# One-hots over the lanes shared between VectorE and GpSimd in a mixture-of-experts placing loop

## The diff under test

In each group the one-hots over the lanes of the tiles 1, 3, 5 and 7 are made by GpSimd and no longer by VectorE. GpSimd does this after its power function `fall`, waits for the places (`PLACED`), and for the same `s_table` as VectorE from the third group on. It signals a group's four one-hots with `s_aside`, and TensorE waits for that as well as for `s_cells`.

```diff
+    s_aside = st.sem("lanes_aside")
+    OTHERS = (1, 3, 5, 7)
...
+            p.wait_ge(s_chain, PLACED)
+            for n in range(GROUPS_T * TOPK):
+                if n >= 2:
+                    p.wait_ge(s_table, n - 1)
+                for k in OTHERS:
+                    j = n * GT + k
+                    last = p.tensor_scalar(lanes[:, n % 2, k, :], r.laneb[:], lo[:, j:j + 1], None, ALU.is_equal)
+                last.then_inc(s_aside, 1)
...
             for n in range(GROUPS_T * TOPK):
+                pe.wait_ge(s_aside, n + 1)
                 pe.wait_ge(s_cells, n + 1)
...
                 for k in range(GT):
                     j = n * GT + k
-                    v.tensor_scalar(lanes[:, n % 2, k, :], r.laneb[:], lo[:, j:j + 1], None, ALU.is_equal)
+                    if k not in OTHERS:
+                        v.tensor_scalar(lanes[:, n % 2, k, :], r.laneb[:], lo[:, j:j + 1], None, ALU.is_equal)
                     last = v.tensor_scalar(cells[:, n % 2, k, 0:SLOTS], r.slotb[:], hi[:, j:j + 1], float(j + 1), ALU.is_equal, ALU.mult)
```

## What the kernel has to compute

```python
probs = jax.nn.softmax(x @ gate_w.T, axis=-1)      # layer 1
w, idx = jax.lax.top_k(probs, 2)
w = w / jnp.sum(w, axis=-1, keepdims=True)
combine = jnp.zeros((T, E)).at[jnp.arange(T)[:, None], idx].add(w)
...
acc = acc + ce[:, None] * (jax.nn.silu(g) * u @ dn.T)   # for each expert
...
return (shared + selected).reshape(B, S, D)        # layer 2 adds a shared expert
```

## Where the time went without the edit

| | us |
|---|---|
| time, median of 3 runs | 3755.76 (3753.72 to 3757.83) |
| profiled execution, its own time | 3759.6 |
| its span | 3757.8 |
| TensorE matmul busy | 3150.6 (84%) |
| VectorE busy | 2525.3 (67%) |
| ScalarE busy | 1992.2 (53%) |
| GpSimd busy | 1128.5 (30%) |

### Its profile

How to read it: one execution, slowest core, us unless ns; L and a number is a source line. 1 busy time by engine, 2 the same in 40 slices (tenths; PEclk the granted TensorE clock), 3 DMA queues, 4 the chain that set the end, 5 groups by cost and what they waited for, 6 DMA issues and landing times. The chain is left out here.

```text
span 3757.8 us, 61674 instructions
## 1 busy us (share of the span) xinstructions
PE 3150.6 (84%) x20415; PEld 1975.6 (53%) x20415; DVE 2525.3 (67%) x7057; ACT 1992.2 (53%) x2981; POOL 1128.5 (30%) x1154
## 2 busy tenths in 40 slices
PE   4759999786659967999999599687678885999899
PEld 2533333344548842222222488566666674887687
DVE  8888997676974468999995744543585345666565
ACT  1238988663214446999999144322332234663464
POOL 3355550112425631001010266246432651001000
PEclk8879999997959988999999599799888997999899
DMA  1034430000021131000000411411201113000100
GB/s 55 1 124 130 129 127 13 1 1 23 1 116 41 43 111 54 24 22 26 20 20 2 168 43 43 139 29 44 73 23 61 44 39 113 1 1 1 65 9 12
DMA packets 87167, 187.18 MB, mean 50 GB/s; under 512 B 23168, under 2 KB 41408, under 8 KB 83792
## 3 DMA queue, kind: packets, MB, share of 16 engines
q1 hardware_dynamic: 60048, 117.66, 9.3%
q0 software_dynamic: 26816, 65.58, 5.7%
HBM read 121.23 MB, written 61.34 MB: 49 GB/s over the span
## 5 line engine op out<-in xcount | busy, mean ns | idle before, releaser
L2473 ACT ACTIVATE core_pr<-core_two 128x1024 f32<-128x1024 f32 (+3 forms) x896 | 787.6, 935 | 49.9 <-PE core_two L2440 46.1
L2509 DVE TENSOR_REDUCE core_mx<-core_one 128x1 f32<-128x512 f32 x778 | 491.7, 684 | 21.6 <-PE core_one L2392 14.3
L2452 PE MATMUL core_ps_o<-core_pr,core_vals 128*32 128x512 f32 (+3 forms) x3584 | 434.6, 560 | 1.8 <-ACT core_oT L2484 1.5
L2392 PE MATMUL core_one<-arena,queries 64*128 64x512 bf16 (+3 forms) x1472 | 375.8, 363 | 28.2 <-PEq L62 18.4
L2440 PE MATMUL core_two<-queries,arena 64*128 64x512 bf16 (+3 forms) x1792 | 342.4, 360 | 9.4 <-ACT core_pr L2473 6.8
L2392 PEld LDWEIGHTS core_one<-arena,queries 64*128 64x128 bf16 x1472 | 113.1, 94 | 296.4 <-DVE core_mx L2509 131.8
L2326 POOL COPY core_vals<-arena 128x288 f32<-128x288 f32 x32 | 14.7, 459 | 689.0 <-PE core_ps_o L2452 689.0
L2503 DVE CUSTOM_DVE_ANT_0 core_junk<-core_one,core_over 128x512 bf16<-128x512 f32 (+4 forms) x334 | 202.2, 644 | 25.7 <-PE core_one L2392 21.0
L2440 PEld LDWEIGHTS core_two<-queries,arena 64*128 64x128 bf16 x1792 | 94.5, 94 | 201.9 <-ACT core_pr L2473 145.6
L2479 ACT ACTIVATE core_over<-core_two 128x1024 f32<-128x1024 f32 (+4 forms) x167 | 159.8, 958 | 56.7 <-PE core_two L2415 47.1
L413 POOL DMA_INDIRECT expert_out<-arena,moe_first_dest_index x142 | 139.5, 982 | 148.4 <-ACT arena L588 129.3
(11 more groups left out here) (612 smaller groups left out, 8117.4 us busy)
## 6 DMA issues: line engine op xcount, KB each, us to landing
arena<-expert_out SPq DMA_DIRECT2D x64, 256.0 KB, 3.5
expert_rows<-arena SPq DMA_DIRECT2D x13, 512.0 KB, 12.6
core_w_raw<-in_m_up POOLq DMA_DIRECT2D x25, 256.0 KB, 3.4
m_hi<-core_w_hi POOLq DMA_DIRECT2D x25, 256.0 KB, 2.4
m_lo<-core_w_lo POOLq DMA_DIRECT2D x25, 256.0 KB, 3.0
q_parts<-qkv_parts SPq DMA_DIRECT2D x16, 384.0 KB, 2.6
k_parts<-qkv_parts SPq DMA_DIRECT2D x16, 384.0 KB, 3.3
queries<-q_parts SPq DMA_DIRECT2D x64, 96.0 KB
```

What stands on the lines that cost most here:

```text
L2392: pe.matmul(one[bank[e]][:, 0:width], q_sb[rows, hq, pair, qt * P:(qt + 1) * P], k_sb[rows, hq, pair, kc * CW:kc * CW + width], start=True ...
L2452: mm = pe.matmul(ps_o[h * 32:(h + 1) * 32, off:CW], vals[:, hq % 2, j, h, :], pr[:, (n * N2 + k) % KEPT, h // 2, h % 2, off:CW], start=(j ...
L2473: a.activation(pr[:, step % KEPT, i, :, off:CW], two[spot[e] % 2][:, :, off:CW], ACT.Exp, scale=HD ** -0.5).then_inc(s_wide, 1)
L2509: v.tensor_reduce(at, scores, AX.X, ALU.max).then_inc(s_read, 1)
```

## Expected

VectorE was taken to bound the placing loop; taking turns with GpSimd would add 0.5 to 1.3 us a group, times 32 groups 18 to 43 us. The middle, 30 us slower, gave 3786 us, range 3738 to 3808.

## Timing with the edit

New time over old: 0.9972, so close to no change.

The changed kernel took 3748.28 us (median of 18 runs, 3735.39 to 3754.71), against 3755.72 us before (18 runs). The ratio is 0.9972, 95% interval 0.9963 to 0.9981: faster by 0.28%, which is 10.5 us of 3755.7 (7 to 14 us by the interval). The two medians themselves lie 7.4 us apart, inside that interval, so the size of the gain is known to a few microseconds only.

A forecast was written before the change was run, and what follows sets the result against it.

The forecast's parts named there:

- VectorE sets the pace of the loop: Placing loop: a group of eight tiles takes 2.89 us, 2.61 us of it VectorE's sixteen small one-hots, about 0.16 us each.
- all 32 groups lie on the path: Placing loop: 8 groups in each of four sparse stages, and the gathers wait for the loop's end.
- if the two engines must take turns: Placing loop: VectorE and GpSimd exclude each other in SBUF, a group costs 3.4 to 4.2 us, 18 to 43 us slower.
- turns for the whole operation: Placing loop: each whole GpSimd one-hot excludes VectorE, so a group costs 2.24 + 2.0 = 4.2 us.
- turns for GpSimd's columns alone: Placing loop: only GpSimd's columns exclude VectorE, so a group costs 2.24 + 4 x 0.3 = 3.4 us.
- the time of free overlap: Whole kernel: 3739 us if GpSimd's one-hots in the placing loop hide beside VectorE's; chance of faster 0.27.
- The prediction's other case: Placing loop: GpSimd's 2.0 us a group stay under VectorE's 2.24 us, kernel 3739 us; chance of faster 0.27.
- GpSimd's operation was estimated at 0.5 us: Placing loop: a 128-column GpSimd one-hot takes 0.2 + 0.3 = 0.5 us, four a group 2.0 us.
- the 2.24 us that remain to VectorE in a group: Placing loop: VectorE's time a group after losing four one-hots, 4 x 0.16 = 0.65 us.
- TensorE's idle time "before each group": Placing loop, stages with a shared expert: TensorE idles 0.42 us before each group, counted as 16 x 0.42 of the best-case gain.

## Afterwards

### Why the prediction was wrong

The main cause of the outcome: the two engines work side by side almost freely, so the work that was taken from VectorE really left the path. In a kernel where VectorE made every one-hot as before and GpSimd made 32 more, unread, beside each of the four loops, the loops grew by 8.2 us in all, 0.064 us for each operation of 0.67 us. Against that stands the 0.16 us by which VectorE's path shortens for each one-hot that it no longer makes. Four moved one-hots a group, in 32 groups, made the loops (from the last step before a loop to the first behind it) 9.5 us shorter and the kernel faster by 0.28% (0.19% to 0.37%), 3748.3 us.

Point by point:

- The prediction said that VectorE sets the pace of the loop and that all 32 groups lie on the path. That was right. The change of the loops agrees with the change of the kernel in every variant timed, within the intervals: -9.5 us in the loops and -10.5 us in the kernel for the change, +8.2 and +9.0 us with the unread operations.
- The step that failed is "if the two engines must take turns", which the forecast of 3786 us rests on. The prediction saw that VectorE's one-hots run in a fast form from SBUF and concluded that 0.3 to 0.5 us of each of GpSimd's operations would be added to VectorE's time, 18 to 43 us slower in all; it took 30 us. The runs showed 0.064 us each. The unread operations cost 8 to 9 us; turns for the whole operation would have made them cost 128 x 0.65 = 83 us, and turns for GpSimd's columns alone, at 2.6 ns a column, 43 us. In that kernel no small one-hot of VectorE started more than about 0.15 us late. So the direction was wrong. That 3748.3 us lies inside the stated range of 3738 to 3808 us does not confirm the mechanism: the range reached down to the time of free overlap.
- The Trainium skill, "SBUF — State Buffer", section "Who interferes with whom", states that whichever of a two-port VectorE operation and a GpSimd operation starts first holds the shared ports for its whole length and the other fully blocks. This case does not agree for operations of this size, if VectorE's are two-port operations, which their slope of under 0.3 ns a column suggests and no trace here shows directly: both engines were at work together nearly all the time, VectorE's 128-column operation took 282 ns on average beside GpSimd and 247 ns without, and GpSimd's took 0.67 us beside VectorE and 0.61 us without. Some interference is there on both sides; that it comes from those ports was not separated from other causes.
- The prediction's other case, in which the operations overlap freely and the kernel ends at 3739 us, had the right mechanism with two terms too small. GpSimd's operation was estimated at 0.5 us from one of 1024 columns and one of 8 columns. Alone it takes 0.61 us, or 0.58 us from start to start, and beside VectorE 0.65 us from start to start, so a group needs 2.61 us of GpSimd and not 2.0. And the 2.24 us that remain to VectorE in a group became 2.56 us by the disturbance, about 4 x 0.08. The two engines came out nearly level: in the first stage VectorE was through at 1115.35 us, and the last multiplication started at 1115.87 us, released by GpSimd.
- That balance was tried from both sides. With three one-hots of a group on GpSimd VectorE set the pace, 2.57 to 2.63 us a group in the first two stages, where an undisturbed VectorE would need 2.40, and the kernel took 3751.3 us. With two, a group took 2.74 us and the kernel 3755.1 us. With five, GpSimd set the pace at about 3.1 us a group and the kernel took 3759.4 us.
- For the stages with a shared expert the prediction took 0.42 us, TensorE's idle time "before each group", as the most that could be gained in a group. The idle time was not the same before each: in the third stage of the kernel before it was 1.01 us ahead of the fifth group and of the eighth, for which VectorE first adds results of the shared expert. This did not decide the outcome: those stages gained 2.3 and 2.7 us of 26.1, about 0.3 us a group, the same as the other two, and in the third one TensorE still waited 0.17 to 0.82 us for VectorE before each of the last four groups. The row of the fifth group before the change:

```profile
2453.55 0.68 PE L486 MATMUL moe_first_bank<-arena 128*128 128x142 bf16 x8 [1.01 <-DVE arena L692]
```

Left open: what disturbs the engines. No run had operations of GpSimd that only write, or VectorE in its slower form, and these would be needed to tell the memory ports from anything else. The rise of GpSimd's operation from 0.61 to 0.67 us and VectorE's late starts are measured; what causes them is not.

### What to carry to other kernels

When a short operation moves from VectorE to GpSimd, take three prices: what VectorE gives up (the distance between starts, here 0.16 us, and not the 0.25 us of the duration), what it loses again by the disturbance (here 0.06 to 0.08 us), and GpSimd's whole time (here 0.65 us, four times VectorE's). Then look for the share at which both engines end together. Of the shares tried (none, two, three, four and five of the sixteen one-hots of a group) four gave the shortest loops, three came within 2.3 us of it over all four loops, and five undid the gain. A cheap way to learn the disturbance in advance is to let GpSimd do the same operations unread beside the old loop.

### What the runs showed of the hardware that was not expected

- A GpSimd comparison of bfloat16 against one scalar for each partition took 0.61 us for 128 columns and 0.44 us for 64 with VectorE idle, about 0.27 us + 2.6 ns a column by the line through these two. The fixed part is larger than the whole 0.21 us that an addition of 8 columns takes on the same engine.
- VectorE in a form of under 0.3 ns a column, all in SBUF, and GpSimd in SBUF ran together for 20 us. For each GpSimd operation of 0.67 us VectorE lost 0.064 us and GpSimd itself 0.07 us, and VectorE's late starts were late by 0.15 us at most.
